# Mixing matrices awaited at their first product, early expert weights, and shares stored so that a partition's eight rows adjoin

## What was changed

TensorE waits for the four copies of the mixing matrices directly before the first product with MIX_U, and no longer before the first mean products. SyncE loads the weights of the first expert tile, its side values, and the first of two weight parts of the second tile before its wait for the sent rows. The token number that goes with each row is counted so that the rows at p, b of a pair of tiles get number 8p + b (before: p + 128b), so the eight shares of one partition stand side by side in `shares_out` and are loaded in one piece. The store of the sum is as before.

```diff
+SIDE = 2 * TILE // P
...
+            def load_weights(k, w):
+                e = sp.value_load(TAB[0:1, 1, k:k + 1], min_val=0, max_val=E1 - 1)
+                sp.dma_start((W1T, W2T)[w][:, k % 2, :, :].bitcast(F32),
+                             wsplit[w, bass.ds(e, 1), :, :, :].rearrange("e p a h -> (e p) a h"))\
+                  .then_inc(S["f1", f"w{w + 1}{k % 2}"], 16)
...
+            load_weights(0, 0)
+            load_side(0)
+            load_weights(0, 1)
+            load_weights(1, 0)
             sp.wait_ge(S["f1", "sent"], 16 * 2 * TOK // P)
...
             for k in range(TILES1):
-                e = sp.value_load(TAB[0:1, 1, k:k + 1], min_val=0, max_val=E1 - 1)
                 if k >= 2:
                     sp.wait_ge(S["f1", "hid"], C1 * (k - 1))
-                sp.dma_start(W1T[:, k % 2, :, :].bitcast(F32), ...
+                    load_weights(k, 0)
...
+                if k >= 1:
+                    load_side(k)
...
+                if k >= 1:
+                    load_weights(k, 1)
...
             def load_pair(n):
                 for c in range(2):
-                    sp.dma_start(YIN[:, n % 4, c, :].rearrange("p (b d) -> p b d", d=D),
-                                 rows_of(shares_out, c * TOK + n * 2 * TILE)).then_inc(S["f1", f"yin{n % 4}"], 16)
+                    first = c * TOK + n * 2 * TILE
+                    sp.dma_start(YIN[:, n % 4, c, :],
+                                 shares_out[first:first + 2 * TILE, :].rearrange("(p b) d -> p (b d)", b=SIDE))\
+                      .then_inc(S["f1", f"yin{n % 4}"], 16)
...
-            g.iota(token_id[:, :], [[P, TOK // P]], base=0, channel_multiplier=1, allow_small_or_imprecise_dtypes=True)
+            g.iota(token_id[:, :].rearrange("p (n b) -> p n b", b=SIDE), [[SIDE * P, NT // 2], [1, SIDE]], base=0,
+                   channel_multiplier=SIDE, allow_small_or_imprecise_dtypes=True)
...
             pe.wait_ge(S["f0", "out"], 1)
-            pe.wait_ge(mixes_ready, 1 + 4 * 16)
+            pe.wait_ge(mixes_ready, 1)
...
                     pe.wait_ge(S["g1", "sd"], g + 1)
+                    if g == 0:
+                        pe.wait_ge(mixes_ready, 1 + 4 * 16)
                     pieces(g, SQ, MIX_U[:, :], 4, "y1s", "m1")
```

More of the change, by code:

```diff
@@ L359, in _, with load_side @@
             sp.wait_ge(S["f1", "side"], 16)
+            def load_weights(k, w):
[3 more added lines that the diff above has]
+                  .then_inc(S["f1", f"w{w + 1}{k % 2}"], 16)
+            def load_side(k):
+                e = sp.value_load(TAB[0:1, 1, k:k + 1], min_val=0, max_val=E1 - 1)
+                sp.dma_start(BT[:, k % 4, :], bsplit[bass.ds(e, 1), :, :].rearrange("e p k -> (e p) k"))\
+                  .then_inc(S["f1", f"bt{k % 4}"], 16)
+            load_weights(0, 0)
+            load_side(0)
+            load_weights(0, 1)
+            load_weights(1, 0)
             sp.wait_ge(S["f1", "sent"], 16 * 2 * TOK // P)
@@ L371, in _ @@
             for k in range(TILES1):
-                e = sp.value_load(TAB[0:1, 1, k:k + 1], min_val=0, max_val=E1 - 1)
                 if k >= 2:
                     sp.wait_ge(S["f1", "hid"], C1 * (k - 1))
-                sp.dma_start(W1T[:, k % 2, :, :].bitcast(F32), wsplit[0, bass.ds(e, 1), :, :, :].rearrange("e p a h -> (e p) a h"))\
-                  .then_inc(S["f1", f"w1{k % 2}"], 16)
+                    load_weights(k, 0)
                 if k >= 4:
@@ L379, in _ @@
                     sp.wait_ge(S["f1", "idx"], k - 3)
-                sp.dma_start(BT[:, k % 4, :], bsplit[bass.ds(e, 1), :, :].rearrange("e p k -> (e p) k"))\
-                  .then_inc(S["f1", f"bt{k % 4}"], 16)
+                if k >= 1:
+                    load_side(k)
                 if k + 2 < TILES1:
@@ L385, in _ @@
                     sp.wait_ge(S["f1", "used"], C1 * (k - 1))
-                sp.dma_start(W2T[:, k % 2, :, :].bitcast(F32), wsplit[1, bass.ds(e, 1), :, :, :].rearrange("e p a h -> (e p) a h"))\
-                  .then_inc(S["f1", f"w2{k % 2}"], 16)
+                if k >= 1:
+                    load_weights(k, 1)
             def rows_of(array, first):
```

## What the kernel has to compute

```python
x = x + L0_gnn(layernorm(x), adj, ...)   # two graph layers and LSTMs over windows of 1 to 4 nodes
x = x + L0_ffn(layernorm(x), ...)        # 32 experts, the best one for each token
x = x + L1_gnn(layernorm(x), adj, ...)   # mixes the nodes with U, the eigenvectors of the normalised Laplacian
x = x + L1_ffn(layernorm(x), ...)        # 8 experts, the best two for each token

# L1_gnn
agg = einsum('mn,bnd->bmd', U.T, features)
h = relu(agg @ W1 + b1)
out = einsum('nm,bmd->bnd', U, h @ W2 + b2)

# L1_ffn
gate_logits = xf @ Wg + bg
top_w, top_i = top_k(gate_logits, 2); top_w = softmax(top_w)
for e in range(8):
    out += w_dense[:, e:e + 1] * (gelu(xf @ W1[e] + b1[e]) @ W2[e] + b2[e])
```

## Where the time went without the edit

| | |
|---|---|
| time, median of 3 runs | 1684.16 us (1683.94 to 1686.73) |
| the profiled execution's own time | 1684.07 us |
| its span in the profile | 1682.3 us |
| PE busy | 1341.3 us (80%) |
| DVE busy | 1230.4 us (73%) |
| ACT busy | 662.1 us (39%) |
| POOL busy | 378.8 us (23%) |
| mean granted TensorE clock | 0.848 |
| DMA moved | 141.34 MB, mean 84 GB/s |

### One profiled run, no edit

How to read it: one execution, slowest core, us unless ns; L and a number is a source line. 1 busy time by engine, 2 the same in 40 slices (tenths; PEclk the granted TensorE clock), 3 DMA queues, 4 the chain that set the end, 5 groups by cost and what they waited for, 6 DMA issues and landing times.

```text
span 1682.3 us, 20665 instructions
## 1 busy us (share of the span) xinstructions
PE 1341.3 (80%) x4980; PEld 836.6 (50%) x4980; DVE 1230.4 (73%) x6115; ACT 662.1 (39%) x1252; POOL 378.8 (23%) x401
## 2 busy tenths in 40 slices
PE   3777767478868778989899999997888349999960
PEld 2555656233335443457633333335777238888850
DVE  5777777798989997534699898683666528888864
ACT  0121111265334333532233333332344238888850
POOL 1000000000000000330440000000477735666660
PEclk9665565599988888998899999998898669999985
DMA  9994000000000000000130000000011147777749
GB/s 342 338 334 146 1 1 1 0 0 1 0 0 0 0 0 1 0 0 1 70 131 1 1 1 0 1 0 2 28 56 52 51 142 234 248 244 247 246 139 299
DMA packets 88521, 141.34 MB, mean 84 GB/s; under 512 B 17281, under 2 KB 65569, under 8 KB 87393
## 3 DMA queue, kind: packets, MB, share of 16 engines
q1 hardware_dynamic: 79328, 121.34, 22.8%
q0 software_dynamic: 9088, 18.89, 3.2%
HBM read 72.14 MB, written 67.99 MB: 83 GB/s over the span
## 4 chain that ended last, share of the span: by engine, by line
PE 60%; DVE 24%; POOL 4%; issue 4%; ACT 3%; DMA 2%; SPq 2%; POOLq 0%; ACTq 0%; DVEq 0%
PE PS L1657 8%; PE PS L1647 7%; PE PS L1587 6%; PE PS L1594 6%; PE PS L1748 4%; PE PS L1750 4%; PE PS L1749 4%; POOL slots L496 4%; PE PS L1498 3%; PE PS L1649 2%; PE PS L1685 2%; PE PS L1477 2%; PE PS L1527 2%; PE PS L1695 2%; PE PS L1626 1%
## 5 line engine op out<-in xcount | busy, mean ns | idle before, releaser
L1587 PE MATMUL PS<-Hh,WL 128*128 x504 | 225.4, 599 | 59.3 <-ACT CX L1360 42.0
L1587 PEld LDWEIGHTS PS<-Hh,WL 128*128 128x128 f32 x504 | 105.7, 213 | 172.7 <-issue 160.9
L458 POOL TENSOR_TENSOR X<-X,Hh 128x512 f32<-128x512 f32 x16 | 26.5, 1693 | 718.6 <-DVE Hh L939 718.6
L503 POOL DMA_INDIRECT shares_out<-NXT,SEND x156 | 159.7, 1024 | 116.1 <-DVE NXT L1271 76.9
L1397 ACT ACTIVATE CX<-PS,B 128x512 f32<-128x512 f32 x128 | 87.2, 685 | 189.0 <-PE PS L1649 188.9
L496 POOL DMA_INDIRECT slots<-XROW,SLOT x128 | 123.8, 967 | 90.8 <-DVE SLOT L1188 50.4
L1657 PE MATMUL PS<-CX,W 128*128 128x512 f32 x256 | 141.9, 641 | 0.0
L1594 PE MATMUL PS<-NX,WL 128*128 128x512 f32 (+1 forms) x288 | 123.1, 575 | 22.8 <-DVE NX L939 22.8
L1288 DVE TENSOR_TENSOR HIDL<-NX,HIDH 128x512 fp32r<-128x512 f32 x156 | 109.2, 700 | 41.8 <-ACT NX L1455 37.5
L1647 PE MATMUL PS<-Hh,W 128*128 (+1 forms) x256 | 133.2, 602 | 1.2 <-ACT WL L1378 0.9
L1454 ACT ACTIVATE HIDH<-PS,BT 128x512 fp32r<-128x512 f32 x156 | 107.4, 688 | 35.2 <-PE PS L1750 23.4
(11 more groups left out here) (456 smaller groups left out, 3063.2 us busy)
## 6 DMA issues: line engine op xcount, KB each, us to landing
slots<-LG SPq DMA_DIRECT2D x30, 1188.0 KB, 16.2
W1T<-wsplit SPq DMA_DIRECT2D x39, 512.0 KB
W2T<-wsplit SPq DMA_DIRECT2D x39, 512.0 KB, 4.7
XR<-slots SPq DMA_DIRECT2D x39, 264.0 KB, 2.8
XROW<-shares_out SPq DMA_DIRECT2D x16, 512.0 KB, 6.7
X<-xT SPq DMA_DIRECT2D x4, 1024.0 KB, 7.8
W<-f1w SPq DMA_DIRECT2D x2, 2048.0 KB, 13.2
wsplit<-W1T SPq DMA_DIRECT2D x8, 512.0 KB, 2.7
```

The source lines that it names most:

```text
L503: g.indirect_dma_start(shares_out, bass.IndirectOffsetOnAxis(ap=SEND[:, k % SENDS, q:q + 1], axis=0), BACK[:, k % 2, q * P:(q + 1) * P], N ...
L1587: ins = mm(wide(PS[:, 4 * u + k, :], p), WIH[:, p - 1, k, :], window(p, i, u, t), start=True, stop=(t == 0))
```

## A guess before measuring

It took GpSimd's sends, TensorE in the expert stage and full DMA engines in the tail as bounds. Gains of 3.1 + 0.7 + 1.2 + 4.2 = 9.2 us turn 1684.16 into 1675.0 us, 8 in 10 between 1670.5 and 1679.5.

## Timing with the edit

New time over old: 0.9948, so faster.

The changed kernel takes 1675.33 us, the median of 5 runs (1674.47 to 1678.94), against 1684.16 us before. The ratio of the runs is 0.9948, 95% interval 0.9933 to 0.9962: 8.8 us faster. The profiled execution took 1674.47 us, its span is 1672.7 us, 9.6 us under the span before.

A forecast was written before the change was run, and what follows sets the result against it.

The forecast's parts named there:

- 3.1 us at the mean products: Preparation to mean products: moving the wait for the mixing matrices frees 3.1 us, passed through to the row lists' end.
- 1.2 us at the first expert product: Start of the expert stage: with weights already loaded, the first product begins about 1.2 us earlier, and this passes on.
- 0.7 us for the clock: Four mean products: shorter TensorE idle time may keep the clock up and save 1.7 us, of which 0.7 counted.
- 4.2 us for the layout: Tail: 4 KB share loads move at 346 GB/s, taking 24.2 us in place of 28.9; 4.2 us counted.
- counted both: Tail: longer runs raise the load rate, and cheaper issues stop holding up the queue; together within the 4.2 us.
- the sentence that the earlier loads pass on whole: Expert stage: TensorE is busy throughout from the first product, so its 1.2 us earlier start passes on too.
- The fear that it would run at a lower clock: Expert stage: 5% less clock adds 13 us to 244, kernel about 1688 us; slower by over 0.2% got 0.03.

## Afterwards

### Why the prediction came out right, and where its steps missed

The forecast was 1675.0 us, and 1675.33 us was measured. The main cause, fewer and longer runs in the final loads, was named. That the total came so near is luck. Of its four terms two had their size where they arose, 3.1 us at the mean products and 1.2 us at the first expert product, but neither passed to the end as told; 0.7 us for the clock did not come, and 4.2 us for the layout was 2.4 too little. The misses cancelled.

**The main cause is the layout of the shares.** With that part alone the kernel took 1677.45 us against 1685.2 us of the kernel before on the same chip (ratio 0.9956, 0.9940 to 0.9972), and the stretch from the first share load to the end fell from 42.4 to 35.8 us. The forecast gave this part 4.2 us; it measured 6.6. The term failed in its rate: it let the longer loads move at 346 GB/s, because slices with stores in them reached that. But 346 was the rate of stores that are themselves of 512-byte runs, not a ceiling. While loads run alone, those with 4 KB runs move at 402 GB/s on average in the changed kernel and at 379 and 387 in two others with the same loads, mostly at 400 to 427; those with 1 KB runs move at about 350 and those with 512 bytes at 290. An estimate: at 400 GB/s the 8.39 MB of loads take 21.0 us in place of 28.9, 7.9 us less, of which 6.6 us reach the end.

**It is the length of the runs that counts, not the queue that issues them.** The forecast counted both. The issues did become cheap: eight in 3.8 us, before in 11.4. But where the old 512-byte loads were issued from two queues, the kernel took 1685.13 us against 1685.11 us before, and the loads went on at 290 GB/s. From 512 bytes at 290 GB/s and 1 KB at 349, one of the 16 DMA engines needs 28.2 and 46.9 ns for a run, which is an estimated 9.5 ns for each run and 18.7 ns for each 512 bytes; by that 4 KB would move at about 411 GB/s, a little above the averages of 379 to 402. Whether the engine itself or the DRAM behind it takes the time of each run is not shown: no run here tells them apart. The Trainium skill, page "DMA: Bandwidth & Descriptors", section "Why small descriptors are slow (HBM only)", tells of a fixed cost of about 3 cycles of the engine's bus for each packet. An estimate by that page, 16 cycles of data and 3 more for 512 bytes at its ceiling of 435 GB/s, gives 366 GB/s: a cost for each run agrees with the trace, its size is too small, as 290 was measured. In its section "Issuing engines are not separate DMA queues" the same page of the Trainium skill says that starting DMAs from several engines saves only the time of the issuing itself; the run with two queues agrees, 42.1 against 42.4 us.

**The mixing wait was worth 3.4 us where 3.8 were counted, but not on the way that was told.** The forecast counted 3.1 us for the wait itself and 0.7 us for a clock that stays up. Moved to the first product with MIX_U, the wait lets the mean products start 0.1 us after GpSimd's last preparation, where it was 3.2: the 3.1 us stood there. The 0.7 us did not come. TensorE's idle time fell from 4.2 to 1.1 us, but its clock had fallen before the products could begin: the granted clock was 0.50 (the level of 1.2 GHz) already from 1147.5 us on, after a stretch in which TensorE was busy for 0.9 of 2.5 us, and it stayed there until 1154. The four products took 3.78 us and not 3.49, the next sixteen 3.21 and not 2.10, and the first mix product came only 1.9 us sooner. The lead was still 1.9 us at 1180. It grew to 3.5 us by another stretch at 1.2 GHz. In the changed kernel that one lies at 1174.5 to 1178 (granted 0.53), where TensorE would have waited for VectorE anyway: a group of products took 3.31 us in place of 2.02, and the wait behind it shrank from 1.79 to 0.50 us. In the kernel before it lies at 1181.5 to 1185 (granted 0.53), where TensorE had no wait to absorb it: a group took 3.38 us, in the changed kernel 1.95. So the clock first took back 1.4 us of the lead of 3.3 us and then returned 1.6 us, by where its slow stretches fell, which the forecast did not foresee. It repeats: with this part alone the first send to the slots came 44.9 us after the last preparation too, against 48.3 us before, and the kernel took 1682.95 us (ratio 0.9985, 0.9975 to 0.9996).

**The early weights gave nothing, where 1.2 us were counted.** The first product does start sooner after the last send, 8.3 us in place of 10.0: 1.2 us of it because the product no longer waits for weights, as counted, and 0.4 us as the loads of the rows go out sooner after the last send. But the loads, 1.6 MB, run beside the sends to the slots, and they begin 1.2 us ahead of a moment at which GpSimd pauses in each of these kernels, before the 114th of its 128 sends. The pause grew from 3.2 to 5.4 us. Three shorter sends ahead of it hid 0.7 us of that, and since GpSimd sets the pace there, the last send comes later by 1.4 us, counted from the first. Alone, this part took 1686.93 us against 1685.2 (ratio 1.0009, 0.9998 to 1.0021), with a pause of 5.3 us. With the same loads held back until the pause had passed (they began at the fifth of the last sixteen sends) it was 3.2 us again. So it is shown that these loads lengthen the pause. What GpSimd waits for in it is not: the profile has no releaser for it, and the DMA queues that carry instructions moved nothing in it. The step that failed is the sentence that the earlier loads pass on whole: it asked what waits for the weights, and not what runs beside them.

**The expert stage** was said to follow unchanged; it took 0.8 us more in the changed kernel (266.6 against 265.9 us), and 265.9 to 266.3 in the other runs. That is too little to give a cause. The fear that it would run at a lower clock did not come true: the granted clock was 0.99 over 246 us of it, before and after.

So 3.4 - 1.4 + 1.7 - 0.8 + 6.6, and 0.2 that passed ahead of the change, make the 9.6 us between the two spans, but for rounding. The sum of the forecast, 9.2, was hit because the underrated layout (2.4 us too little) paid for the early weights and the expert stage.

### What to carry to other kernels

Where DMA engines are full, choose the order of rows in a DRAM scratch array so that the reader of it gets long runs: an indirect scatter writes one row at a time anyway, and here the new numbers for its rows took 6.6 us off the end, while the stage with the scatters took 266.1 us with that part alone and 265.9 before. Do not read the rate of a new pattern off slices in which the old pattern still runs. A load moved to an "empty" time is free only if what runs then does not use the DMA; look for the engine that sets the pace there, and let the load start just early enough; here that brought the short pause back, but no gain in time clear of the noise.

### What the runs showed of the hardware

- Loads from DRAM to SBUF on one core, while nothing else moved, ran at 290 GB/s with runs of 512 bytes, at about 350 with 1 KB, and at 379 to 402 on average with 4 KB (slices from 349 to 427). Stores with runs of 512 bytes moved at about 346, faster than loads with the same runs.
- The issue of a 512 KB load took SyncE about 1.4 us with 1024 runs (eight in 11.4 us), 0.9 us with 512 (eight in 7.2 us) and 0.5 us with 128 (eight in 3.8 us).
- In a row of 128 indirect DMAs that are issued one after the other every 1.26 us, one pause of 3.2 to 3.4 us stands before the 114th in each kernel; 1.6 MB of other loads at that moment made it 5.3 to 5.4 us.
- A mark that stood after eight sends in GpSimd's program let loads go at 1346.94, when only four of those eight had run: it was set ahead of the sends before it.
- An idle time of TensorE that shrank from 4.2 to 1.1 us did not keep its clock at the upper level: it had fallen before either idle time was over. What a stretch at 1.2 GHz costs hangs on where it falls: 1.3 us more for a group of sixteen products cost nothing where TensorE waited for VectorE behind it.
